# A field-interaction tower on one core: the ids loaded first, and the transposes of a stage placed three steps ahead of it

### What does this kernel compute?

```python
e = jnp.stack([tbl_f[ids[:, f]] for f in range(32)], axis=1)      # 512 x 32 x 64
p, q = e[:, ROW], e[:, COL]                                       # 496 pairs
kp = jnp.einsum('bpj,ipj->bpi', p, kernel)                        # kernel 64 x 496 x 64
z = jnp.sum(kp * q, axis=-1)                                      # 512 x 496
h = jnp.concatenate([z, dense_ctx], axis=1)                       # 512 x 512
h = jnp.maximum(h @ W_top1 + b_top1, 0.0)
h = jnp.maximum(h @ W_top2 + b_top2, 0.0)
y = h @ W_top3
```

### Which lines change?

The load of the ids and of the row numbers is issued ahead of the loads for the first one-hot stage. The ids are laid out in memory so that each partition reads one run of 512 B, where it read four runs of 128 B. The transposes of stage l + 1 stand three steps (two blocks and the diagonal) ahead of the end of stage l, where they stood nine ahead; in stages of up to three steps nothing moves.

```diff
-FIELDS_AHEAD = 9
+FIELDS_AHEAD = 3
...
+            sp.dma_start(ids_sb[:].rearrange("p t f -> p (t f)"), ids).then_inc(ids_in, 16)
+            sp.dma_start(row_no[0:SMALL_P, :], row_numbers).then_inc(row_no_in, 16)
             small_loads(0)
-            sp.dma_start(ids_sb[:], ids.rearrange("(t p) f -> p t f", p=P)).then_inc(ids_in, 16)
-            sp.dma_start(row_no[0:SMALL_P, :], row_numbers).then_inc(row_no_in, 16)
             for n in range(RAW_BUFS):
                 load(n)
...
-    laid["ids"] = arrays["ids"]
+    laid["ids"] = np.ascontiguousarray(arrays["ids"].reshape(BT, P, FIELDS).transpose(1, 0, 2)).reshape(P, BT * FIELDS)
```

### What did one profiled run look like?

One profiled execution on the slowest core, in us unless ns is written; L12 is line 12 of the kernel. 1 busy time (PEld: TensorE's weight loads), 2 busy tenths in 40 slices (PEclk: granted clock), 3 DMA queues, 4 the chain that ended last, 5 costly groups with the idle time before them and its releaser, 6 DMA issues.

```text
span 289.9 us, 3332 instructions
## 1 busy us (share of the span) xinstructions
PE 258.6 (89%) x1164; PEld 129.8 (45%) x1164; DVE 198.3 (68%) x213; ACT 116.4 (40%) x185; POOL 121.7 (42%) x118
## 2 busy tenths in 40 slices
PE   0260759998999999999999999999999999999997
PEld 0240623444544545545544554554544555553341
DVE  1485476488779897888788886887869876872021
ACT  1144589497964837080532701902620800000011
POOL 0387777777777877777778600000000000000000
PEclk9995595699999999999999999999999999999999
DMA  4619715589856739191815508609406000000000
GB/s 151 211 65 232 180 23 127 144 226 256 202 129 177 172 96 231 39 236 29 223 46 121 146 2 224 213 10 250 106 1 145 3 0 0 2 0 0 1 0 0
DMA packets 13724, 32.02 MB, mean 110 GB/s; under 512 B 3975, under 2 KB 4487, under 8 KB 13708
## 3 DMA queue, kind: packets, MB, share of 16 engines
q1 hardware_dynamic: 10124, 28.14, 37.0%
q0 software_dynamic: 3584, 3.68, 5.2%
HBM read 15.55 MB, written 0.00 MB: 54 GB/s over the span
## 4 chain that ended last, share of the span: by engine, by line
PE 78%; DMA 7%; POOL 6%; issue 3%; ACT 2%; DVE 2%; SPq 0%
PE z_ps L631 26%; PE slot L599 22%; PE slot L600 19%; POOL gathered L395 6%; PE slot L646 5%; DMA gathered<-tbl,ids_sb 4%; DMA ids_sb<-ids 3%; PE slot L594 3%; PE slot L670 2%; ACT e_moving L433 1%; DVE one_hot L503 1%; PE z_ps L676 1%; DVE k_parts L486 1%; ACT e_moving L450 0%; DVE prod L534 0%
## 5 line engine op out<-in xcount | busy, mean ns | idle before, releaser
L534 DVE TENSOR_TENSOR prod<-slot,e_pair 128x1024 f32<-128x1024 f32 x120 | 141.4, 1218 | 40.1 <-PE slot L600 39.8
L395 POOL DMA_INDIRECT gathered<-tbl,ids_sb x112 | 121.0, 1080 | 43.4 <-issue 33.5
L599 PE MATMUL slot<-e_moving,k_split 128*128 128x512 f32 x240 | 101.4, 423 | 0.2 <-DVE prod L534 0.2
L600 PE MATMUL slot<-e_moving,k_split 128*128 128x512 f32 x240 | 95.4, 397 | 0.0
L631 PE MATMUL z_ps<-prod,select 128*32 128x512 f32 (+1 forms) x512 | 86.4, 612 | 0.2 <-DVE prod L534 0.2
L450 ACT CAST e_moving<-e_parts 64x512 fp32r<-64x512 f32 x112 | 69.2, 618 | 4.3 <-DVE e_parts L520 1.9
L599 PEld LDWEIGHTS slot<-e_moving,k_split 128*128 128x128 f32 x240 | 45.6, 190 | 50.6 <-DVE prod L534 27.4
L600 PEld LDWEIGHTS slot<-e_moving,k_split 128*128 128x128 f32 x240 | 45.8, 191 | 8.0
L441 ACT CAST e_parts<-slot 128x512 fp32r<-128x512 f32 x14 | 8.2, 586 | 89.8 <-PE slot L594 89.6
L631 PEld LDWEIGHTS z_ps<-prod,select 128*32 128x32 f32 (+1 forms) x512 | 12.3, 109 | 38.2 <-issue 34.5
L594 PE MATMUL slot<-ident,gathered 128*128 128x128 f32 x56 | 10.3, 314 | 15.8 <-DMA gathered<-tbl,ids_sb 12.3
(11 more groups left out here) (29 smaller groups left out, 70.8 us busy)
## 6 DMA issues: line engine op xcount, KB each, us to landing
k_split<-k_parts SPq DMA_DIRECT2D x60, 256.0 KB, 4.6
k_raw<-k_pairs SPq DMA_DIRECT2D x15, 512.0 KB
gathered<-tbl,ids_sb POOLq DMA_INDIRECT x112
shared<-small_ids SPq DMA_DIRECT2D x2, 512.0 KB
shared<-w SPq DMA_DIRECT2D x1, 1024.0 KB, 8.1
shared<-tbl SPq DMA_DIRECT2D x4, 250.0 KB
k_diag<-k_parts SPq DMA_DIRECT2D x4, 128.0 KB, 2.9
shared<-w SPq DMA_DIRECT2D x1, 512.0 KB, 7.6
```

What stands on the lines that cost most here:

```text
L395: nc.gpsimd.indirect_dma_start(gathered[:, g % GATHER_BUFS, t, f, :], None, tables[field], bass.IndirectOffsetOnAxis(ap=ids_sb[:, t, field ...
L534: nc.vector.tensor_tensor(to.rearrange("p (f b) -> p f b", f=2), ps[:].rearrange("p (f b) -> p f b", f=2), other, ALU.mult).then_inc(produ ...
L599: nc.tensor.matmul(ps, weights, e_moving[:, l % 2, f, 0, :], start=True, stop=False)
L600: return nc.tensor.matmul(ps, weights, e_moving[:, l % 2, f, 1, :], start=False, stop=True)
```

### How fast was the old version?

| | |
|---|---|
| median of 3 runs | 289.63 us (288.83 to 294.64) |
| profiled execution, its span | 289.9 us |
| TensorE matmul busy | 258.6 us, 89% |
| VectorE busy | 198.3 us, 68% |
| ScalarE busy | 116.4 us, 40% |
| GpSimd busy | 121.7 us, 42% |
| TensorE waits, longest three | 12.5 us (one-hots), 11.4 us (gather), 3.5 us (copies of stage 2) |
| ids, issue to landing | 8.8 us |

### What was expected?

Prediction: TensorE, bound by its own work after the start, would stall at twelve stage starts waiting for ScalarE's copies. Sum: 289.6 - 7 (start) + 29 (stalls) = 312 us, range 301 to 338, leaning up for a slower clock.

### Faster or slower?

The edit cost 10.5% of the run time.

| | before | after |
|---|---|---|
| median | 289.80 us (288.83 to 294.64, 4 runs) | 320.75 us (318.25 to 321.63, 4 runs) |
| ratio after to before | | 1.1055, 95% interval 1.0981 to 1.1129 |
| span of the profiled execution | 289.9 us | 319.5 us |
| TensorE matmul busy | 258.6 us | 266.6 us |
| mean granted clock | 0.953 | 0.941 |

The page of the kernel after: the span, TensorE's line of the first part, and its busy share and granted clock in 40 slices, in tenths.

What follows compares the result with a forecast made beforehand.

Steps and rivals of the forecast that it cites:

- The stalls: Starts of stages 4 to 15: TensorE stands about 2.4 us at each of twelve, adding 29 us.
- The step: Late stage: copies end 6.1 us after the transposes, while two blocks and the half-sized diagonal take about 3.8 us.
- The clock: Behind the 2.4 us stalls: granted clock may or may not fall; if so, tens of us added, in the range only.
- the start: Front of the kernel: ids issued first and in longer runs bring gathers earlier, taking 7 us off.
- the gathers would move by 7 us or more: Start: first gather about 7 us earlier than 11.02 us; the transposes gain that or more.
- the second set of one-hot products: Start: paced by VectorE and the first chunks' splits, gains about 7 us; TensorE is bound by its own work after it.
- this did not hide in the gain: Start: one-hot tables were to come about 1 us later, hidden in the earlier start.
- Gathers and buffers: Stages 4 to 15: gathers and their buffers were to have slack at the stage starts; no size given.

### Why was the prediction right in its direction, and where its terms were off?

**The main cause.** The kernel took 320.75 us because, with the transposes only three steps ahead, TensorE stands at the start of each of the stages 4 to 15. (A stage takes two of the 32 fields; its forms are the matmuls of the pair matrices with the fields moved into place.) After the transposes of a stage, ScalarE needs about 6 us for two reads and eight copies, in three stages with 0.47 us of waiting for VectorE's low part among them, and the stage's first form waits for the last copy. Three steps of TensorE's work cover only part of that. In the late stage at 207 us the transposes began at 207.31 us, the work put behind them ran out, and TensorE stood for 2.70 us until the last copy ended at 214.08. Twelve such waits, 0.7 to 2.7 us each, sum to 26.2 us. With the four copies of the low part left out (so the result lacks that part) and as many matmuls as before, the stalls were gone and the span fell from 319.5 to 288.5 us; about 5 us of that is a slow clock from 40 to 50 us, ahead of the stalls, that this run did not have. With the transposes five steps ahead instead of three the kernel took 287.17 us; with nine steps and the new load of the ids, 286.27 us.

**The stalls.** The prediction worked out 6.1 us of copies against 3.8 us of work, 2.4 us a stage, 29 us in all (the two lengths give 2.3 and 28). Measured were 26.2 us, 2.2 in the mean. The step held: both lengths were read in one late stage of the kernel before, where the same chain was hidden, and behind the transposes at 207.31 us the chain again took 6.1 us (207.97 to 214.08). The stalls differ because the sums of products fall unevenly on the stages: behind the transposes at 207.31 us one batch of sums ran (1.07 us), and the stall was 2.70 us; behind those at 104.64 us two ran, and it was 1.71; behind those at 75.88 us two ran, the one of 2.03 us, and it was 0.71. Behind those at 232.89 us two ran, but the chain was 0.47 us longer by the wait for VectorE, and the stall was 2.15 us.

**The clock.** The prediction knew of a 3.45 us wait followed by a granted clock of 0.50, left open whether shorter stalls do the same, called it tens of us if they do, and put it in the range but not in the sum. They did, in part: in the 5 us behind five of the twelve stalls the clock was 0.66 in the mean, behind the other seven 1.00, which lost 5 x 5.00 x 0.34 = 8.5 us. This is the main term that put the forecast of 312 us below the 320.75 measured; the start's 2.1 us too much and the stalls' 2.8 us too much nearly cancel. Its size varies: with the old load of the ids and the same three steps, and stalls of 25.4 us in sum, the clock was down behind eight of the twelve, which lost about 13 us. The forms show the two levels directly: behind the wait at 39.17 us they start 0.43 us apart, and at 208.04 us 0.23 us apart, half and full speed, 1.2 and 2.4 GHz. The Trainium skill (TensorE: Matmul & The Clock Gate, Part 1, "What's actually happening") says that a gate sets the clock to one of these two states by how busy the engine has been lately; the trace agrees with the two states by these two spacings, and with the cause only in part: the five falls counted here stand behind stalls of 2.15 to 2.70 us, but stalls of the same lengths also left the clock at 1.00.

**The start.** The prediction took 7 us off; the profiles show 4.9 us (transposes of stage 3 at 39.17 instead of 44.08 us). It was right that the gathers would move by 7 us or more: the first one began at 2.80 us instead of 11.02. The step that fell short is the second set of one-hot products, put at about 7 us earlier: it began at 28.30 us instead of 32.66, 4.4 us. What takes over in front of it is stage 0. Its one-hot tables landed 1.6 us later (ScalarE's first cast of one began at 12.16 us instead of 10.57), and this did not hide in the gain: it passed into the copies of stage 0, which began at 22.41 instead of 20.67 us, and TensorE, which takes the forms of stage 0 before the second set, waited 5.83 us for them. Behind that, with the new load alone, the landing of the first chunk of pair matrices held TensorE for another 3.0 us. That kernel measured 286.27 us, 0.9885 of the kernel before (0.9851 to 0.9920), about 3.3 us less.

**The landing of the ids.** It fell from 8.8 to 1.8 us. The Trainium skill (DMA: Bandwidth & Descriptors, Specifications) puts the smallest transfer that runs at full rate at 512 B; the runs of the ids went from 128 to 512 B. The trace fits that, but the ids were also issued first, and no run here takes the two apart.

**Gathers and buffers.** The prediction said that these have slack at three steps ahead. GpSimd did wait 20.6 us for buffers, and TensorE waited for no gather: true, but the stalls probably gave the gathers time. Without the low copies, and so without the stalls, a gather wait of 4.01 us appeared at 69.33 us.

### What carries over to other kernels?

How far ahead a stage's preparation must stand in a shared program order is a length of time: measure the whole chain behind it, up to the last release (here 6.1 us), and compare it with the in-order work that is left in front of the consumer (here 3.8 us with three steps, 6.8 with five). Below that length each stage pays about the difference; above it more distance gained next to nothing here (287.17 us with five steps, 286.27 with nine). Count the clock with the stalls: here 26.2 us of short waits cost 8.5 us more in one kernel, and 25.4 us cost about 13 us more in another.

### What was not expected of the hardware?

Stalls of nearly the same length had different effects on the clock: of the six of 2.69 or 2.70 us in the profile of the changed kernel, the clock fell behind those that ended at 70.24, 128.37, 214.18 and 266.19 us and stayed at 1.00 behind those at 96.56 and 168.28; of the three of 2.15 us it fell behind the one at 189.63. What separates them was not found. Nor was the clock of the start the same from execution to execution: from 40 to 50 us it was 0.50 in the changed kernel, but 0.94 to 1.00 with the new load and five or nine steps, with the old load and three steps, and without the low copies.

The old load of the ids left the start open to chance. The last gather of stage 1 left GpSimd at 24.4 us in the kernel before and at 22.9 us in the same kernel with the transposes three steps ahead, and the transposes that wait for it came 6.5 and 2.3 us after it. The moves of the first pair matrices begin in between, from 23.7 us on, and the DMA engines are at 0.97 to 1.02 of their time from 25 to 30 us, so a collision with them is the likely reason; it was not tested. With the ids first, that gather leaves at 12.7 us, and four runs of that kernel spread over 0.9 us.
